# A graph attention layer on one core: the rows stage's DMA, beta's rows and the last head rearranged

## The chip, the core and the metric

One NeuronCore of a Trainium2 chip runs the whole program. The time is the device time of one execution in microseconds. Three runs of the kernel before took 1551.43 to 1557.17 us, median 1554.37. In the text PE is TensorE, DVE VectorE, ACT ScalarE, POOL GpSimd and SP SyncE; SP issues most DMAs and computes nothing.

## The reference

One layer of graph attention over 8 batches of 2048 nodes with 256 features, 4 heads of 64, and an adjacency of integers (0 or an edge type 1 to 5; in the data drawn here 0 or 1):

```
h = relu(layernorm(x)); h_h = h @ W[h]                          per head
weight[i,j] = leaky_relu(a_src[h,t]·h_h[i] + a_dst[h,t]·h_h[j])  where adj[i,j] = t+1, slope 0.01
attention = softmax(weight over j), -1e9 where adj[i,j] = 0
o = relu(attention @ h_h + bias) + h_h
out = x + (o - mean(o)) / sqrt(var(o) + 1e-6) * gamma + beta     mean and var over the head's 64
```

The kernel computes it for edges of type 1 with products of exponentials in place of a softmax matrix. A leaky relu has two branches, so exp(weight) is a product of a term of i and a term of j in either branch, and which branch holds is one bit per pair: the comparison of the score of i with minus the score of j. At the end the kernel checks that this shortcut was allowed (no other edge types, values in range). If not, a general path computes everything again; with this data it is skipped.

## The kernel before, in words

The program has five blocks one after the other, with a barrier of all engines between two of them.

**Setup** (`setup_block`, L172): SP loads the weights, batch 0 of x, the attention vectors, bias, gamma and beta broadcast to 128 partitions (L208), and batch 1 of x (L210), and waits for the three broadcasts. DVE takes the statistics of batch 0 (L261).

**Rows** (`rows_block`, L269): for every batch b, 16 tiles of 128 nodes. It is a software pipeline in slots: each engine has its own straight list of what it does in slot t of 16 (ACT) or r of 8 (the others), and work on a tile lags behind by a written number of slots, over the batch's end if need be. In a slot:

- ACT normalizes a tile of x (`norm`, L478), copies h from PSUM into `haug` (L487), the turned scores into `scoreT` (L496), takes exponentials (L506, L509) and the high halves of the tables (`split_hi`, L519), and in slot 14 takes the square root of the variances of the next batch (`take_deviation`, L470), for which the last mean and variance must be done.
- PE turns the normalized tiles (L550), multiplies them by the weights (L561, four PSUM buffers, each free when DVE has copied its scores), and computes the scores once more, turned (L570).
- DVE copies the turned tiles out of PSUM (L636), copies the scores (L653), builds the tables (`make_uv`, L664), and for the next batch takes statistics (`take_stats`, L606) in slots 2, 3, 4, 4 and aggregates them (`take_mean_var`, L612) in slots 3, 4, 5, 5; slot 6 inverts the deviation (L620).
- POOL subtracts the high half for the low halves of the tables (L384) and issues casts of the adjacency (`cast_unit`, L780: int32 in DRAM to a byte per pair in DRAM), one in each of batches 0 to 4.
- SP loads the next x (L403) when the norm of the batch that held the buffer is over, stores h (L416), scores (L420), turned scores (L423), the tables in four parts (L409) and the sums of h (L440), each behind its own wait, in the order of the code. In the last two batches it turns cast units by a transposing DMA (L785) and loads what the next block wants first.

`all_batches` (L344) writes batches 0 and 1 out, puts batches 2 to 5 in a loop of two iterations (two batches in the body), and writes 6, 7 and a tail out. This holds for SP, ACT, PE and DVE; POOL's list has no loop. `STORES` (L43) counts the stores of rows of a batch that a wait counts: h, scores, turned scores.

**Edges** (`edges_block`, L789): 32 heads (8 batches of 4), each in 4 passes of 512 target nodes. For the next head ACT compares 16 tiles of scores (L1000) and so makes the bits; DVE masks the bits with the turned adjacency (L1130, L1136), combines PSUM with the factors of i (`evacuate`, L1152; `fold`, L1162), and does the head's normalization, nine wide operations spread over the passes of the next two heads (L1174 to L1226). ACT copies half of PSUM (`copy_v`, L1011) and squares (L1022). PE does 128 accumulated products per pass (L1088 to L1096). SP loads tables, scores, h and y ahead; POOL issues one cast when the head before has been centred (L889), five units ahead of the turning. y starts as x plus beta: for batch 0 DVE adds beta; for the others SP writes 2048 rows of beta to DRAM once, from the input beta (L951, in the second head of batch 0), SP copies x to a scratch in DRAM (`copy_x`, L919), POOL adds the beta rows there by an accumulating DMA (L771), and SP loads the sum as y.

After the last turn DVE finishes the last two heads in order (L1293 to L1311), each operation over all 16 tiles, and SP stores the last batch's y in one DMA of 2 MB (L980) and waits for it.

**Verdict** (`verdict_block`, L1314): DVE reduces the collected adjacency bytes (L1327), POOL reduces that and the extreme scores over partitions (L1344, L1347), DVE compares and writes the verdict (L1330 to L1339). **General** (`general_block`): reads the verdict and does nothing here.

## Time and profile before

| | us |
|---|---|
| median of 3 runs | 1554.37 |
| the profiled execution's own time | 1553.65 |
| its span | 1551.6 |
| PE busy | 1378.5 |
| DVE busy | 1436.2 |
| ACT busy | 1301.6 |
| POOL busy | 170.4 |

All times in the rows are microseconds from the start of the span. Engine busy times overlap, and a busy PE is one whose matmuls are in flight. Columns of the views: a timeline row has start, length, engine, line, operation, result <- operands, shape, count, and in brackets the idle time just before and what released it. `DMA_DIRECT2D` on SPq or POOLq is the issue, not the transfer. A row of windows has the window, its length, then busy time and number of instructions of PE, its weight load (PEld), DVE, ACT and POOL, the granted TensorE clock (1.00 is 2.4 GHz, 0.50 is 1.2), the mean busy share of the 16 DMA engines, and GB/s. A row of waits has who waited for whom, total, times and longest. A row of DMA issues has the count, KB each and the median time from issue to landing.

### The profile page before, as it was taken

The numbers are of one execution on the slowest core, as the hardware profiler recorded it, in microseconds if no ns is written. First come the engines' busy times: TensorE is split into PE (matmuls) and PEld (weight loads), VectorE is DVE, ScalarE is ACT, GpSimd is POOL, SyncE is SP. The second block draws the span as 40 slices with busy tenths as digits, with TensorE's granted clock in tenths as the row PEclk, the third lists the DMA queues.
The fourth block names the chain that finished last, engine by engine and source line by source line (L and its number), as shares of the span: only waits on it lengthen the run. The fifth ranks groups of instructions, "written<-read, shape, count | busy, mean of one in ns | idle before, by whom it ended". The sixth has DMA issues, their size and how long they took to land. (4 is left out here: it accounts for less than half of the span.)

```text
span 1551.6 us, 44187 instructions
## 1 busy us (share of the span) xinstructions
PE 1378.5 (89%) x18864; PEld 1221.9 (79%) x18864; DVE 1436.2 (93%) x2519; ACT 1301.6 (84%) x1231; POOL 170.4 (11%) x125
## 2 busy tenths in 40 slices
PE   4989889738699999999999999999999999999990
PEld 3544454438599999999999899999999999998990
DVE  3989788977599999999999999999999999999994
ACT  2878788669599999999999999999999999999910
POOL 0444455610000000000000000000000000000000
PEclk9999999959799999999999999999999999999995
DMA  7799989994949886967888699769886976955001
GB/s 153 194 303 285 277 283 312 313 266 112 121 86 202 209 250 123 210 190 215 166 166 238 151 199 194 244 113 192 219 248 127 212 192 193 183 142 197 30 2 55
DMA packets 219938, 293.44 MB, mean 189 GB/s; under 512 B 147384, under 2 KB 149824, under 8 KB 207168
## 3 DMA queue, kind: packets, MB, share of 16 engines
q1 hardware_dynamic: 215280, 242.39, 50.6%
q0 software_dynamic: 4464, 48.24, 25.8%
q8 instruction: 149, 2.44, 0.6%
q14 instruction: 45, 0.37, 0.1%
HBM read 284.58 MB, written 138.16 MB: 272 GB/s over the span
## 5 line engine op out<-in xcount | busy, mean ns | idle before, releaser
L1088 PE MATMUL m_ps<-uv,mask 128*128 128x130 f16 x8192 | 1053.9, 222 | 47.3 <-DVE other L1136 32.5
L1000 ACT ACTIVATE bits<-s_row,neg_now 128x2048 int8<-128x2048 f32 x502 | 972.8, 1996 | 8.0 <-DMA s_row<-score_cols 3.9
L1096 PE MATMUL m_ps<-uv,other 128*128 128x130 f16 x7168 | 910.6, 223 | 1.9 <-issue 1.9
L1088 PEld LDWEIGHTS m_ps<-uv,mask 128*128 128x128 fp8e4 x8192 | 815.1, 100 | 76.0 <-issue 76.0
L1096 PEld LDWEIGHTS m_ps<-uv,other 128*128 128x128 fp8e4 x7168 | 706.3, 99 | 3.0 <-issue 3.0
L1130 DVE TENSOR_TENSOR mask<-bits,at 128x1024 int32<-128x1024 int32 x256 | 311.4, 1217 | 0.3 <-ACTq L1057 0.2
L1136 DVE TENSOR_TENSOR other<-mask,at 128x768 int32<-128x768 int32 (+1 forms) x256 | 277.7, 1085 | 0.0
L1093 PE MATMUL m_ps<-uv,at 128*128 128x130 f16 x1024 | 206.9, 224 | 0.0
L1091 PE MATMUL m_ps<-minus_v,mask 128*128 128x130 f16 x1024 | 206.6, 223 | 0.0
L561 PE MATMUL h_ps<-wx,normed_t 128*128 128x296 f32 x512 | 150.4, 440 | 29.6 <-DVE score L653 29.6
L1152 DVE SCALAR_TENSOR_TENSOR v_part<-m_ps,rho_now,v_part 128x130 f32<-128x130 f32 x512 | 144.5, 345 | 31.8 <-ACT v_part L1011 31.8
L384 POOL TENSOR_TENSOR tables<-whole,tables 128x1040 f16<-128x1040 f32 x64 | 143.8, 2249 | 146.4 <-ACT tables L519 146.4
L561 PEld LDWEIGHTS h_ps<-wx,normed_t 128*128 128x128 f32 x512 | 97.8, 201 | 59.6 <-DVE score L653 22.7
L664 DVE TENSOR_TENSOR whole<-haug,uv_exp 128x520 f32<-128x520 f32 x128 | 130.3, 1058 | 0.0
L1011 ACT ACTIVATE v_part<-m_ps 128x520 f32<-128x520 f32 x128 | 75.6, 591 | 61.4 <-PE m_ps L1096 61.3
L780 POOL DMA_DIRECT2D edge_pairs<-adj_dram x32 | 16.6, 519 | 985.3 <-DVE o L1196 981.5
L1082 PE MATMUL m_ps<-lone,eps_row 1*128 1x260 f16 x512 | 78.9, 273 | 37.6 <-ACT minus_v L1017 32.4
L1091 PEld LDWEIGHTS m_ps<-minus_v,mask 128*128 128x128 fp8e4 x1024 | 102.8, 100 | 0.0
L1093 PEld LDWEIGHTS m_ps<-uv,at 128*128 128x128 fp8e4 x1024 | 102.1, 100 | 0.0
L1143 DVE TENSOR_TENSOR any_edge<-any_edge,at 128x512 int32<-128x512 int32 x128 | 87.7, 685 | 0.0
L519 ACT ACTIVATE tables<-whole 128x1040 f16<-128x1040 f32 x64 | 69.9, 1092 | 16.8 <-DVE whole L664 16.2
L1082 PEld LDWEIGHTS m_ps<-lone,eps_row 1*128 1x128 bf16 x512 | 38.0, 93 | 57.5 <-issue 40.7
(88 smaller groups left out, 1038.2 us busy)
## 6 DMA issues: line engine op xcount, KB each, us to landing
uv_rows<-tables SPq DMA_DIRECT2D x32, 1040.0 KB, 8.0
uv<-uv_rows SPq DMA_DIRECT2D x32, 1040.0 KB
edge_pairs<-adj_dram POOLq DMA_DIRECT2D x32, 1024.0 KB, 14.7
s_row<-score_cols SPq DMA_DIRECT2D x32, 1024.0 KB, 8.4
h_rows<-haug SPq DMA_DIRECT2D x8, 2080.0 KB
h_own<-h_rows SPq DMA_DIRECT2D x8, 2080.0 KB, 18.3
xt<-x_dram SPq DMA_DIRECT2D x8, 2048.0 KB, 10.0
out_dram<-y SPq DMA_DIRECT2D x8, 2048.0 KB, 7.5
```

Of the source, the lines that this page charges most:

```text
L384: nc.gpsimd.tensor_tensor(half_of(r, 1), whole_of(r), half_of(r, 0), ALU.subtract).then_inc(lo_done, 1)
L561: last = nc.tensor.matmul(h_ps[t % 4][:, 0:DIM + PROJ], normed_t[t // 4 % 2][:, k, t % 4 * P:(t % 4 + 1) * P], wx[:, k, :], start=k == 0, ...
L664: nc.vector.tensor_tensor(whole[t // 2 % WHOLES][:, :, t % 2, :].rearrange("p h (k e) -> p h k e", k=2), haug[q][:, t, :, :].unsqueeze(2). ...
L1000: one = nc.scalar.activation(of_node(bits[q][:].bitcast(I8), j), s_row[q][:], ACT.Sign, scale=-1.0, bias=neg_now[q][:, j:j + 1])
L1082: nc.tensor.matmul(sums[:, it, 0:2 * COLS], eps_row[:], lone[q][:].rearrange("o k l e -> o (k l e)"), start=True, stop=False)
L1088: nc.tensor.matmul(sums[:, it, 0:COLS], tile_of(mask[u % 2], j, it), uv[q][:, j, 0:COLS], start=False, stop=False)
L1091: nc.tensor.matmul(sums[:, it, COLS:2 * COLS], tile_of(mask[u % 2], j, it), minus_v[q][:, j, :], start=False, stop=False)
L1093: nc.tensor.matmul(sums[:, it, COLS:2 * COLS], tile_of(at[u], j, it), uv[q][:, j, COLS:2 * COLS], start=False, stop=False)
L1096: last = nc.tensor.matmul(sums[:, it, COLS:2 * COLS], tile_of(other[u % 2], j, it), uv[q][:, j, COLS:2 * COLS], start=False, stop=j == til ...
L1130: nc.vector.tensor_tensor(half_words(mask[u % 2], m), mine, half_words(at[u], m), ALU.bitwise_and).then_inc(masks_done, 1)
L1136: nc.vector.tensor_tensor(half_others(other[u % 2], m), half_others(mask[u % 2], m), half_others(at[u], m), ALU.bitwise_xor).then_inc(othe ...
L1152: last = nc.vector.scalar_tensor_tensor(out=v_part[u % 2][:, it, :], in0=sums[:, 0:COLS], scalar=rho_now[:, UNIT_TILES * u + it, h:h + 1], ...
```

## The change

- Scores are stored only turned; the store of rows of scores and its DRAM tensor go, `STORES` is 2, and the general path reads the turned ones.
- x is loaded in halves with a semaphore each: the second half of the next batch where the whole was loaded, the first half of the batch after the next as soon as half of this batch has been normalized.
- `all_batches` writes all batches out; there is no loop.
- DVE takes statistics for the next batch in slots 0, 1, 2, 3 and aggregates them in slots 1, 2, 3, 4.
- POOL issues four casts in the rows block and the fifth at the start of the edges block, just ahead of the one issued there already.
- Beta's rows are written from the broadcast copy in SBUF.
- The last head is finished in two halves of 8 tiles, its y stored in two halves; the head before it is finished first. The reduction of the adjacency bytes moves from the verdict block into this stretch of DVE, and POOL's reductions to the end of its list in the edges block.

The diff, cut to its core:

```diff
-STORES = 3
+STORES = 2
+def load_x_half(sp, x_rows, xt, x_loaded, b, q, m):
+    tiles = xt[q].shape[1]
+    half = tiles * P // 2
+    rows = slice((2 * b + m) * half, (2 * b + m + 1) * half)
+    sp.dma_start(tile_pairs(xt[q][:, m * tiles // 2:(m + 1) * tiles // 2, :]), in_pairs(x_rows[rows, :])
+                 ).then_inc(x_loaded[q][m], 16)
...
-        def all_batches(engine, slots_of_batch):
...
+        def all_batches(slots_of_batch):
+            for b in range(batches + 1):
+                slots_of_batch(b, b % 2)
...
                 def slots(b, q):
-                    if b < CASTS_AHEAD:
+                    if b < slots_of_batch:
                         cast_unit(nc, pool, adj_rows, edge_dram, edge_cast, b, q)
...
-                    wait_apart(sp, e_copied, done(tiles * b + tiles - 1), passed)
-                    sp.dma_start(in_pairs(score_dram[rows, :]), tile_pairs(score[q][:])
-                                 ).then_inc(rows_stored[q], 16)
                     wait_apart(sp, sT_copied, done(groups * b + groups - 1), passed)
...
-                    if not (is_at(b, 0) or is_at(b, batches - 1) or is_at(b, batches)):
+                    if 0 < b < batches - 1:
                         wait_apart(sp, normed_done, done(tiles * b - 1), passed)
-                        load(b + 1, 1 - q)
+                        load_x_half(sp, x_rows, xt, x_loaded, b + 1, 1 - q, 1)
...
                         store_uv(b - 1, 1)
                         store_sum(b - 1)
+                    if b < batches - 2:
+                        wait_apart(sp, normed_done, done(tiles * b + tiles // 2 - 1), passed)
+                        load_x_half(sp, x_rows, xt, x_loaded, b + 2, q, 0)
...
                             for g in range(groups):
-                                if r == min(g + 2, 4):
+                                if r == g:
                                     take_stats(b + 1, 1 - q, 4 * g)
-                                if r == min(g + 3, 5):
+                                if r == g + 1:
                                     take_mean_var(b + 1, 4 * g)
...
                     if n > 0:
                         pool.wait_ge(centred, done(n - 1))
+                    if n == 0:
+                        cast_unit(nc, pool, adj_rows, edge_dram, edge_cast, slots, slots % 2)
...
+                pool.wait_ge(byte_done, 1)
+                nc.gpsimd.partition_all_reduce(most[:].rearrange("p a h -> p (a h)"),
...
-                        flat = beta.rearrange("h e -> (h e)").rearrange("(o n) -> o n", o=1)
-                        sp.dma_start(betas_dram[:, :], flat.to_broadcast([span, DIM])).then_inc(betas_filled, 16)
+                        sp.dma_start(betas_dram.rearrange("(p t) c -> p t c", p=P),
+                                     beta_b[:].unsqueeze(1).to_broadcast([P, tiles, DIM])).then_inc(betas_filled, 16)
...
                 invert_deviation(n - 1)
                 scale(n - 1)
+                times_gamma(n - 1, batches - 1, HEADS - 2)
+                add_to_y(n - 1, batches - 1, HEADS - 2)
+                last_half(0)
+                evacuate(passes - 2, batches - 1, slots - 2, HEADS - 1)
                 fold(passes - 2, n, slots - 2)
...
+                last_variance(0)
+                dve.wait_ge(checked, done(passes - 1))
+                nc.vector.tensor_reduce(byte[:], any_edge[:].bitcast(U8), axis=AX.XY, op=ALU.max
+                                        ).then_inc(byte_done, 1)
+                last_sum(0)
                 evacuate(passes - 1, batches - 1, slots - 1, HEADS - 1)
                 fold(passes - 1, n, slots - 1)
...
+                last_half(1)
+                last_variance(1)
+                last_sum(1)
```

`last_half(m)` is the reciprocal, the weighting, bias, relu plus h, the sum and the centring of 8 tiles; `last_variance(m)` the sum of squares, `last_sum(m)` the reciprocal, scaling, gamma and the addition to y. ACT does `last_square(0)`, the last `copy_v`, `last_deviation(0)`, `last_square(1)`, `last_deviation(1)` in this order.

## Rows read from the trace of the kernel before

**Rows 1.** The page: its head, and the instruction queue of its third part.

```profile
span 1551.6 us, 44187 instructions
...
q8 instruction: 149, 2.44, 0.6%
```

**Rows 2.** Busy time by engine, window 191.5 to 225.3 us: one batch, the sixth.

```profile
191.50:225.30 33.80, 29.31 (x113) 17.02 (x112) 31.55 (x107) 27.66 (x60) 17.88 (x8) 0.95 0.78 274
```

**Rows 3.** Waits of VectorE, 46.6 to 300 us: total us, times, longest.

```profile
DVE normed_t L636 <- PE t_ps L550: 17.0, 11, 3.7
DVE score L653 <- ACT haug L487: 7.3, 15, 1.5
DVE stats L606 <- DMA xt<-x_dram: 6.3, 2, 4.3
```

**Rows 4.** Timeline of SyncE, batch 2: start us, us, what, [idle before <- releaser].

```profile
92.36 7.98 SPq L420 DMA_DIRECT2D score_rows<-score  x1
```

**Rows 5.** Timeline of VectorE at the starts of batches 4 and 5.

```profile
163.22 0.42 DVE L636 TENSOR_SCALAR_CACHE_REDUCE normed_t<-t_ps 128x256 f32<-128x256 f32 x1 [3.71 <-PE t_ps L550]
...
198.66 0.41 DVE L636 TENSOR_SCALAR_CACHE_REDUCE normed_t<-t_ps 128x256 f32<-128x256 f32 x1
```

**Rows 6.** Timeline of PE at the start of batch 4.

```profile
157.63 0.60 PE L550 MATMUL t_ps<-ident,normed 128*128 128x128 f32 x4
```

**Rows 7.** Timeline of VectorE, slots 4 and 5 of batch 1.

```profile
74.33 2.67 DVE L606 BATCH_NORM_STATS2 stats<-xt 128x6 f32<-128x256 f32 x8
...
77.82 1.29 DVE L664 TENSOR_TENSOR whole<-haug,uv_exp 128x520 f32<-128x520 f32 x2
```

**Rows 8.** Timeline of PE, the same slots.

```profile
77.93 3.61 PE L561 MATMUL h_ps<-wx,normed_t 128*128 128x296 f32 x8 [3.25 <-DVE score L653]
```

**Rows 9.** ScalarE's line 470: what its idle time waited for, in all.

```profile
  DVE mean_var L612: 20.8, 6
```

**Rows 10.** Waits of VectorE, 260 to 300 us.

```profile
DVE normed_t L636 <- PE t_ps L550: 5.8, 5, 3.1
```

**Rows 11.** DMA issues: count, KB each, median us to landing.

```profile
edge_pairs<-adj_dram POOLq DMA_DIRECT2D x32, 1024.0 KB, 14.7
...
out_dram<-y SPq DMA_DIRECT2D x8, 2048.0 KB, 7.5
...
betas<-L_gnn_ln_beta_dram SPq DMA_DIRECT2D x1, 2048.0 KB, 36.0
```

**Rows 12.** Timeline of ScalarE, second head's first comparisons.

```profile
337.95 3.90 ACT L1000 ACTIVATE bits<-s_row,neg_now 128x2048 int8<-128x2048 f32 x2 [3.90 <-DMA s_row<-score_cols]
```

**Rows 13.** Timeline of SyncE, the last store.

```profile
1532.36 0.39 SPq L931 DMA_DIRECT2D out_dram<-y  x1
```

**Rows 14.** Busy time by engine, window 400 to 405 us.

```profile
400.00:405.00 5.00, 0.00 (x0) 0.00 (x0) 0.00 (x0) 0.00 (x0) 0.00 (x0) 0.50 1.00 63
```

**Rows 15.** Timeline of PE in the hole.

```profile
408.31 0.29 PE L1088 MATMUL m_ps<-uv,mask 128*128 128x130 f16 x1 [14.13 <-issue]
```

**Rows 16.** Timeline of VectorE in the hole.

```profile
412.63 1.14 DVE L1152 SCALAR_TENSOR_TENSOR v_part<-m_ps,rho_now,v_part 128x130 f32<-128x130 f32 x4 [12.92 <-ACT v_part L1011]
```

**Rows 17.** Timeline of GpSimd: casts of three successive heads.

```profile
398.88 0.50 POOL L780 DMA_DIRECT2D edge_pairs<-adj_dram  x1 [76.17 <-DVE o L1196]
453.31 0.50 POOL L780 DMA_DIRECT2D edge_pairs<-adj_dram  x1 [53.94 <-DVE o L1196]
...
489.50 0.52 POOL L780 DMA_DIRECT2D edge_pairs<-adj_dram  x1 [34.66 <-DVE o L1196]
```

**Rows 18.** Timeline of VectorE, the last head and the verdict.

```profile
1516.39 1.13 DVE L1152 SCALAR_TENSOR_TENSOR v_part<-m_ps,rho_now,v_part 128x130 f32<-128x130 f32 x4 [1.77 <-ACT v_part L1011]
...
1526.64 1.22 DVE L1202 TENSOR_REDUCE stat<-scaled 128x16 f32<-128x1024 f32 x1 [1.12 <-ACT scaled L1022]
...
1539.88 2.29 DVE L1327 TENSOR_REDUCE byte<-any_edge 128x1 f32<-128x2048 uint8 x1 [7.61 <-PEq L877]
1546.22 0.17 DVE L1330 TENSOR_SCALAR good<-column 128x4 f32<-128x4 f32 x1 [4.05 <-POOL top_byte L1347]
```

More of the change, by code:

```diff
@@ L128, in build @@
         column = sb(keep, "column", [P, HEADS], F32)
+        byte = sb(keep, "byte", [P, 1], F32)
+        top_byte = sb(keep, "top_byte", [P, 1], F32)
+        most = sb(keep, "most", [P, 3, HEADS], F32)
         extremes = sb(keep, "extremes", [P, 3, HEADS], F32)
@@ L165, in build @@
                     h_dram, uv_dram, scoreT_dram, hsum_dram, eps_row, bias_b, gamma_b, beta_b,
-                    rho, neg_d, eps, any_edge, turned, beta, xb_dram, betas_dram, ahead, stored)
-        verdict_block(nc, sb, ps, sem, extremes, any_edge, verdict, column)
+                    rho, neg_d, eps, any_edge, extremes, byte, top_byte, most, turned, beta, xb_dram, betas_dram, ahead, stored)
+        verdict_block(nc, sb, ps, sem, top_byte, most, verdict, column)
         general_block(nc, sb, ps, sem, batches, tiles, all_tiles, x_rows, adj_rows, out_rows, h_dram,
-                      score_dram, scoreT_dram, ident32, bias_b, gamma_b, beta_b, eps, verdict)
+                      scoreT_dram, ident32, bias_b, gamma_b, beta_b, eps, verdict)
 def setup_block(nc, sb, ps, sem, W, a_src, a_dst, bias, gamma, beta, wx, eps_row, ident32,
@@ L369, in _ @@
                     pool.sem_inc(one, START)
[L370 removed]
+                for one in (*x_loaded[0], *x_loaded[1], *rows_stored, *uv_stored, sum_stored, *at_loaded):
                     pool.sem_inc(one, 16 * START)
@@ L400, in _ @@
             def _(sp):
-                def load(b, q):
-                    rows = in_pairs(x_rows[bass.ds(at(b) * span, span), :])
-                    sp.dma_start(tile_pairs(xt[q][:]), rows).then_inc(x_loaded[q], 16)
                 def store_uv(b, g):
@@ L790, in edges_block @@
                 h_dram, uv_dram, scoreT_dram, hsum_dram, eps_row, bias_b, gamma_b, beta_b,
-                rho, neg_d, eps, any_edge, turned, beta, xb_dram, betas_dram, ahead, stored):
+                rho, neg_d, eps, any_edge, extremes, byte, top_byte, most, turned, beta, xb_dram, betas_dram, ahead, stored):
     span = tiles * P
@@ L979, in _ @@
                     head_window(batches - 1, h, True)
-                store_y(batches - 1)
-                sp.wait_ge(y_stored, 16 * (START + batches))
+                for m in (0, 1):
+                    rows = slice(batches * span - (2 - m) * span // 2, batches * span - (1 - m) * span // 2)
+                    sp.wait_ge(y_done, done(heads - 1 + m))
+                    sp.dma_start(in_pairs(out_rows[rows, :]),
+                                 tile_pairs(y[:, m * tiles // 2:(m + 1) * tiles // 2, :])).then_inc(y_stored, 16)
+                sp.wait_ge(y_stored, 16 * (START + batches + 1))
             @block.scalar
@@ L1310, in _, with verdict_block @@
[L1310 to L1314 removed]
+                last_half(1)
+                last_variance(1)
+                last_sum(1)
+def verdict_block(nc, sb, ps, sem, top_byte, most, verdict, column):
     with ExitStack() as s:
[L1317 to L1319 removed]
@@ L1402, in _ @@
                         sp.wait_ge(y_stored, 16 * n + 16)
-                        for to, row in ((edge, adj_rows), (source, score_dram), (x_own, x_rows)):
+                        for to, row in ((edge, adj_rows), (x_own, x_rows)):
                             sp.dma_start(to[:], row[rows, :]).then_inc(own_loaded, 16)
+                        with nc.allow_non_contiguous_dma(reason="only in the general path"):
+                            sp.dma_start(source[:], scoreT_dram[:, rows].rearrange("c p -> p c")
+                                         ).then_inc(own_loaded, 16)
                         sp.dma_start(by_head(h_own), h_dram[rows, :].rearrange(
```

140 lines of the change are left out of this document (82 added, 58 removed).

## The prediction

> **What bounds the kernel now.** I read the page first: a span of 1551.6 us, and an instruction queue that fetched 149 packets of 2.44 MB together [rows 1]. That is 16 KB a packet; I use it below. The chain of waits covers only the last 12 us, so everything before comes from windows and timelines. Four places matter.
>
> The rows stage runs from 24 to 317 us. One undisturbed batch takes 33.80 us, and VectorE is busy for 31.55 of them [rows 2]: VectorE sets the pace, with PE (29.3) and ScalarE (27.7) close behind. Between 46.6 and 300 us VectorE waits 17.0 us for transposes, 7.3 for ScalarE's copies and 6.3 for x to arrive [rows 3]. These 30.6 us are the most that this stage can give without less VectorE work.
>
> The second is the start of the edge stage, the third a hole from 394 to 412 us, the fourth the end, where one engine after the other works alone. In the rest of the edge stage VectorE, ScalarE and PE all stand at 9 tenths and the change touches nothing.
>
> **The rows stage, step by step.**
>
> *x in halves.* Half of a batch's x is asked for half a batch earlier. The 6.3 us of waiting for x [rows 3] go: the first half is loaded over half a batch early, and the second, asked for when the whole was, has half the bytes before it. Two of its quarters are needed one or two slots earlier than now, so the second half could be late instead: between 0 and 6.3 back. I take 0, since the score store that stood in the same queues goes too.
>
> *Scores stored only turned.* The eight stores of 320 KB in 160-byte rows go; one kept SyncE's queue for 7.98 us [rows 4], and the stores of the tables wait behind it. No compute engine waits for such a store in the trace, so by itself this is worth 0; it is what keeps x on time. The cover is the lag of the tables by nearly a batch; were that gone, the 8 us would appear in each batch.
>
> *No loops.* At the loop's back edge VectorE begins batch 4's first copy at 163.22 after 3.71 us of idling. The trace blames the transposes, but PE did those from 157.63 on, and they take 0.60 us; at the start of batch 5, where nothing jumps, the same copy at 198.66 waits for nothing [rows 5, 6]. So the 3.7 us are the jump. I count 3.7. The Trainium skill, Advanced Engine Details and Errata, section Control Flow Timing, gives a compare-and-branch about 108 ns; by that the term would be 0.1 us and the sum 3.6 us smaller. The row speaks against it here, and the row decides.
>
> *Statistics spread.* Now slot 4 holds a lump of 2.67 us of statistics for the next batch, and the aggregates come in slot 5; PE meanwhile waits 3.25 us for scores and then runs its eight products in 3.61 us; ScalarE waits for the mean and variance, 20.8 us in 6 batches [rows 7 to 9]. After the change each of slots 0 to 3 holds one quarter and the last aggregate is done in slot 4. VectorE executes the same instructions, so its 31.6 us remain. What can go is its idling that the late aggregate and PE's late start cause: 30.6 less 6.3 (x), less 3.7 (jump), less 5.8 from 260 us on, in the last batch, which has no next one [rows 10], so 14.8 us. Bounds: 0, if the waits only change places, and 14.8. I take half, 7, because VectorE still stands behind PE in some slots and GpSimd's tensor operations will overlap it more.
>
> *Four casts instead of five in the stage.* The fifth is put with another behind the first passes. It frees DMA in batch 4, counted at 0.
>
> Rows stage: 6.3 + 3.7 + 7 = 17 us, between 8 and 25.
>
> **Start of the edge stage.** Two casts (1 MB written each, 14.7 us to land [rows 11]) are issued where one was. ScalarE waits 3.90 us for the second head's score row until 337.95 [rows 12] and then paces the first head, so whatever delays this row is paid in full. The two casts share one queue, the second behind the first, and the first is already there now. I take 0; the bounds are 0 and one third of a cast's 14.7, 5 us. Setup: two more DMA issues of about 0.4 us, as the one at the end [rows 13], before the broadcasts are waited for, one of them ahead of these: 0.5 us lost, at most.
>
> **Beta's rows.** At 375 us SyncE starts 2 MB read from one 1 KB row in DRAM and written 2048 times: 36.0 us to landing, where the store of y, also 2 MB and from SBUF, takes 7.5 [rows 11]. In these microseconds the DMA engines are full (1.00) and move only 63 GB/s [rows 14]. PE stands still for 14.13 us with nothing to wait for, and VectorE for 12.92 after it; GpSimd's casts, released once per head, stand 54.4 us apart (398.88 to 453.31) and 36.2 the next time [rows 15 to 17]. So this head costs 18.2 us too much. My reading: PE waits for its own instructions, 16 KB packets that queue behind the slow reads. With the source in SBUF the write should land in some 8 to 15 us and the hole close. I count 18; bounds 0 and 18.2. The copy of x is still issued right behind it, but in later batches it goes with a store and a load of y and no such hole exists.
>
> A page of the Trainium skill speaks against this. Runtime: NRT & Kernel Launch, section Instruction fetch mechanics, says that sequential fetch is hidden behind the issue floor. By that rule PE's 14 us are no fetch and may stay, and the sum would be 22 instead of 40. The trace shows a standstill in straight-line code without a releaser, which the rule doesn't foresee. It is the first rival below.
>
> **The end.** Now VectorE finishes the last two heads almost by itself. The store of y is issued at 1532.36 [rows 13] and has landed by 1539.9; only then come the byte maximum (2.29 us), GpSimd's reduction over partitions, and at 1546.22 the first of seven verdict operations [rows 18]. After the change the byte maximum lies in the time of ScalarE's square root, GpSimd's reduction beside the last half head, and half of y is stored early. VectorE's own chain grows: +2.3 for the byte maximum; nine wide operations of 1.22 us and a gap each become two of 0.7 (two of 520 elements took 1.29 [rows 7]), +1.3; second reciprocals +0.5; of the 1.77 and 1.12 us of waits [rows 18] some 1.8 filled. So y's last half is issued at about 1532.4 + 2.3 = 1534.7. Half a store lands in 3.75 (half of 7.5) to 7.5; I take 5.5, nearer the middle: 1540.2. The verdict starts at 1540.3 instead of 1546.2: 5.9 us, of which I take 5.5. Bounds 3 and 7.5. If GpSimd's reduction were not covered, its 4 us would be back.
>
> **Sum.** 17 + 18 + 5.5 - 0.5 = 40 us. The profiled execution took 1553.65 us (span 1551.6): 1553.65 - 40 = 1513.7. It stands 0.7 us below the median of the runs, 1554.37, so I say 1514. About 0.5%, some 8 us, is what can be told from no change.
>
> **Rivals.**
> - *The hole at 394 us stays* (PE's standstill is not beta's doing, or the write from SBUF is as slow, so that the change doesn't do what it says). For: the same 2048 pieces of 1 KB, and the copy of x behind them. Against: 63 GB/s beside 7.5 us for as many bytes of y [rows 11, 14]. Time: 1514 + 18 = 1532. Chance 0.13.
> - *Only the named waits go in the rows stage*: x's and the jump's 10 us, and the statistics move VectorE's waits to other slots. For: 31.55 us of VectorE work against a period of 33.80 [rows 2]. Time: 1521. Chance 0.2.
> - *The whole 14.8 us go* and the end gives 7: 1514 - 7.8 - 1.5 = 1505. For it: PE's 3.25 us of waiting and its slow products behind it would both vanish [rows 8]. Chance 0.14.
> - *Slower*: the rows stage becomes straight-line code, fetched in 16 KB packets through DMA engines that are nearly full there. PE alone has some 235 matrix instructions in a batch [rows 2], so a packet or so for each. If a fetch is held up as at 394 us, 14.1 us each, three of them eat the gain and four give 1514 + 56.5 = 1570. Against: batches 0, 1, 6 and 7 are straight-line now and show no such hole, and the queues get emptier. Chance 0.02.
>
> **How the numbers follow.** The forecast has 0.5, and 0.01 is left for gains that are all small. The range goes from 1497 (every bound at its best: 25 + 18.2 + 7.5 = 50.7, and a few microseconds for work that I hold constant) to 1533, which takes in the first rival and the casts' 5 us on the second. Faster by over 0.5%: all but the last rival and the leftover, 0.97; within 0.5% 0.01; slower 0.02.
>
> **What would show it.** In the profile after: no row of over 2 us for VectorE before the first copy of batch 4; no wait for x; ScalarE's wait before its square root of the deviations near 1 us instead of 3.5; batches of 32 to 33 us and the edge stage's first bits at about 304 instead of 321; beta's rows landed in under 15 us, no PE standstill over 3 us, and casts 36 to 37 us apart from the second on; the first verdict operation 5 to 6 us nearer to the last store's issue plus 7.5. The prediction is wrong if the hole stays, if batches still take 34 us, or if ScalarE's wait for the second score row passes 9 us.

## The result and the profile after

The change makes the kernel faster, by half of what was forecast: a median of 1533.4 us (1533.03 to 1533.9, 4 runs) against 1555.1 for the kernel before on the same chip, a ratio of 0.9863, 95% interval 0.9844 to 0.9883. That is 21.7 us instead of 40, and 1533.4 lies just outside the range of 1497 to 1533. The profiled execution took 1533.9 us and its span is 1532.1. From the page of the kernel after, its head, busy times and the instruction queue:

```profile
span 1532.1 us, 43698 instructions
...
PE 1370.7 (89%) x18864; PEld 1216.1 (79%) x18864; DVE 1451.6 (95%) x2530; ACT 1302.9 (85%) x1233; POOL 167.9 (11%) x125
...
q8 instruction: 150, 2.46, 0.6%
```

Six marks in both traces cut the span. The first bits of the edge stage start at 321.28 and now at 318.26. The casts of the second and third head are GpSimd's [rows 17], now at 406.80 and 442.99. "Last variance" is the end of VectorE's sum of squares of the head before the last, 1510.68 and now 1500.23. The first verdict operation starts at 1546.22 [rows 18] and now at 1529.19.

| stretch | before | after | difference | forecast |
|---|---|---|---|---|
| start to first bits | 321.28 | 318.26 | -3.0 | -17 + 0.5 |
| to the cast of the second head | 77.60 | 88.54 | +10.9 | 0 |
| to the cast of the third head | 54.43 | 36.19 | -18.2 | -18 |
| to the last variance | 1057.37 | 1057.24 | -0.1 | 0 |
| to the first verdict operation | 35.54 | 28.96 | -6.6 | -5.5 |
| to the end of the span | 5.38 | 2.91 | -2.5 | 0 |
| sum | 1551.6 | 1532.1 | -19.5 | -40 |

So the two middle readings held, and two steps failed: the rows stage gave 3 us, not 17, and the first head, costed at nothing, lost 10.9.

**Rows stage after.** One undisturbed batch by engine (us, then busy time of each engine, granted clock, DMA share, GB/s), to be held against [rows 2]:

```profile
185.30:220.80 35.50, 29.95 (x118) 16.75 (x117) 33.60 (x108) 28.13 (x60) 17.16 (x9) 1.00 0.70 249
```

The period went up from 33.80 to 35.50 us. VectorE is busy for 33.60 us instead of 31.55, with one instruction more in the count. Its waits in this batch are 1.8 us (2.1 before). VectorE's waits in the whole stage (total us, times, longest), against [rows 3], show that the waits forecast to go did go:

```profile
DVE score L656 <- ACT haug L490: 11.1, 13, 1.5
DVE stats L609 <- DMA xt<-x_dram: 1.4, 2, 0.8
DVE normed_t L639 <- PE t_ps L553: 1.3, 1, 1.3
```

13.8 us are left of 30.6. In the same window VectorE's busy time grew from 222.04 to 238.72 us. Not all of that is slower work, since the window holds some more of it (119 table products in the records against 116). VectorE's groups that changed in the undisturbed batch (busy us, mean ns of one), first of the kernel before:

```profile
L664 DVE TENSOR_TENSOR whole<-haug,uv_exp 128x520 f32<-128x520 f32 x16 | 15.9, 1032 | 0.0
...
L702 DVE TENSOR_SCALAR neg_d<-score 128x64 f32 x1 | 0.2, 213 | 0.0
```

and of the kernel after:

```profile
L667 DVE TENSOR_TENSOR whole<-haug,uv_exp 128x520 f32<-128x520 f32 x17 | 19.7, 1194 | 0.0
...
L705 DVE TENSOR_SCALAR neg_d<-score 128x64 f32<-128x64 f32 x1 | 1.0, 972 | 0.0
```

The table product takes 162 ns more on average, 2.6 us in 16, and the small `neg_d` goes from 0.2 to 1.0 us, with the same shapes. (The sums of groups count overlaps of neighbours twice, so they don't add up to the 2.05 us.)

**First head after.** ScalarE's wait for the second head's score row, against [rows 12]:

```profile
345.91 15.25 ACT L1018 ACTIVATE bits<-s_row,neg_now 128x2048 int8<-128x2048 f32 x8 [14.88 <-DMA s_row<-score_cols]
```

14.88 us instead of 3.90; the prediction had written that it is wrong if this wait "passes 9 us". It is. DMA by 5 us (us, engines, granted clock, share, GB/s):

```profile
323.00:328.00 5.00, 0.00 (x0) 0.00 (x0) 5.00 (x6) 5.00 (x4) 0.00 (x0) 0.50 1.05 131
328.00:333.00 5.00, 1.02 (x4) 0.42 (x4) 4.83 (x6) 2.25 (x3) 0.00 (x0) 0.50 1.07 172
333.00:338.00 5.00, 4.05 (x44) 4.08 (x45) 5.00 (x6) 0.00 (x0) 0.00 (x0) 0.57 0.72 110
338.00:343.00 5.00, 5.00 (x89) 5.00 (x87) 3.56 (x4) 0.00 (x0) 0.00 (x0) 1.00 1.03 138
343.00:348.00 5.00, 5.00 (x82) 4.64 (x80) 0.00 (x0) 2.09 (x2) 0.00 (x0) 1.00 0.96 372
```

The clock of 0.50 at first is TensorE's lower level, 1.2 GHz; in this trace it has no matrix work from 300 us until these first passes. It shows 0.50 here in the variant without the second cast as well.

**The hole is gone.** GpSimd's casts in the heads that had it, against [rows 17]:

```profile
406.80 0.50 POOL L783 DMA_DIRECT2D edge_pairs<-adj_dram  x1 [85.96 <-DVE o L1227]
442.99 0.50 POOL L783 DMA_DIRECT2D edge_pairs<-adj_dram  x1 [35.69 <-DVE o L1227]
...
479.18 0.52 POOL L783 DMA_DIRECT2D edge_pairs<-adj_dram  x1 [34.66 <-DVE o L1227]
```

36.2 us apart from the second on; beta's rows land in 15.8 us instead of 36.0 [rows 11], and PE's longest wait from 385 to 420 us is 2.1 us.

**The end.** VectorE (start, us, tiles, idle before):

```profile
1510.39 2.27 DVE L1383 TENSOR_REDUCE byte<-any_edge 128x1 f32<-128x2048 uint8 x1
1512.59 0.19 DVE L1362 RECIPROCAL stat<-stat 128x8 f32<-128x8 f32 x1
...
1521.02 0.69 DVE L1354 TENSOR_REDUCE stat<-scaled 128x8 f32<-128x512 f32 x1 [0.69 <-ACT scaled L1089]
1522.07 0.20 DVE L1362 RECIPROCAL stat<-stat 128x8 f32<-128x8 f32 x1 [0.37 <-ACT stat L1094]
...
1523.76 0.69 DVE L1372 TENSOR_TENSOR y<-y,scaled 128x512 f32<-128x512 f32 x1
1529.19 0.17 DVE L1403 TENSOR_SCALAR good<-column 128x4 f32<-128x4 f32 x1 [4.74 <-PEq L881]
```

The byte maximum lies before the first half's reciprocal. GpSimd's reductions start at 1512.90 and 1513.71, long before they are needed, and after the byte maximum VectorE's only idle times are 0.69 and 0.37 us for ScalarE and 4.74 us for the last store.

### The profile page after: what moved, and what is told of

The parts are those of the page before. It is cut to its first block and busy times, and to the rows that moved or that the text cites. A ratio compares the mean times of both kernels' runs of the same rounds, so it can differ in the third digit from the quotient of the medians.

```text
span 1532.1 us, 43698 instructions
## 1 busy us (share of the span) xinstructions
PE 1370.7 (89%) x18864; PEld 1216.1 (79%) x18864; DVE 1451.6 (95%) x2530; ACT 1302.9 (85%) x1233; POOL 167.9 (11%) x125
## 5 line engine op out<-in xcount | busy, mean ns | idle before, releaser
L1119 PE MATMUL m_ps<-uv,mask 128*128 128x130 f16 x8192 | 1052.5, 222 | 32.9 <-DVE other L1167 32.8
L564 PE MATMUL h_ps<-wx,normed_t 128*128 128x296 f32 x512 | 142.5, 422 | 27.9 <-DVE score L656 27.8
L1183 DVE SCALAR_TENSOR_TENSOR v_part<-m_ps,rho_now,v_part 128x130 f32<-128x130 f32 x512 | 144.3, 344 | 23.9 <-ACT v_part L1029 23.9
L387 POOL TENSOR_TENSOR tables<-whole,tables 128x1040 f16<-128x1040 f32 x64 | 139.8, 2186 | 148.4 <-ACT tables L522 148.3
L667 DVE TENSOR_TENSOR whole<-haug,uv_exp 128x520 f32<-128x520 f32 x128 | 141.6, 1146 | 0.0
L564 PEld LDWEIGHTS h_ps<-wx,normed_t 128*128 128x128 f32 x512 | 93.2, 192 | 58.3 <-DVE normed_t L639 35.0
## 6 DMA issues: line engine op xcount, KB each, us to landing
edge_pairs<-adj_dram POOLq DMA_DIRECT2D x32, 1024.0 KB, 14.1
```

The source lines that it names most:

```text
L387: nc.gpsimd.tensor_tensor(half_of(r, 1), whole_of(r), half_of(r, 0), ALU.subtract).then_inc(lo_done, 1)
L564: last = nc.tensor.matmul(h_ps[t % 4][:, 0:DIM + PROJ], normed_t[t // 4 % 2][:, k, t % 4 * P:(t % 4 + 1) * P], wx[:, k, :], start=k == 0, ...
L667: nc.vector.tensor_tensor(whole[t // 2 % WHOLES][:, :, t % 2, :].rearrange("p h (k e) -> p h k e", k=2), haug[q][:, t, :, :].unsqueeze(2). ...
L1119: nc.tensor.matmul(sums[:, it, 0:COLS], tile_of(mask[u % 2], j, it), uv[q][:, j, 0:COLS], start=False, stop=False)
L1183: last = nc.vector.scalar_tensor_tensor(out=v_part[u % 2][:, it, :], in0=sums[:, 0:COLS], scalar=rho_now[:, UNIT_TILES * u + it, h:h + 1], ...
```

## The experiments

Ten kernels ran. Each was timed in three rounds beside the kernel before on its chip, whose median was 1551.95, 1552.31 or 1552.46 us; a ratio is to that one. Line numbers shift a little with the edits. The theories are named as in the quoted texts.

### The statistics back in their old slots

```
-                                if r == g:
+                                if r == min(g + 2, 4):
                                     take_stats(b + 1, 1 - q, 4 * g)
-                                if r == g + 1:
+                                if r == min(g + 3, 5):
                                     take_mean_var(b + 1, 4 * g)
```

> The changed kernel with the statistics of the next batch back in slots 2, 3, 4, 4 (aggregates 3, 4, 5, 5), all else as changed. Theory A (the earlier slots push VectorE's table products into the time in which GpSimd's own tensor operations run, and both slow down): a steady batch goes from 35.5 us back to about 33.9, VectorE's table product from 1136 ns mean to about 1040, and the kernel from 1533.4 to about 1525. Theory B (the added time of a batch comes from the straight-line code or from x in halves): batches stay at 35.5 us and the time at 1533.

Measured: 1529.02 us (1528.1 to 1529.4), ratio 0.985 [0.9833, 0.9866]. The first bits start at 312.24, 6.0 us before those of the change, 9.0 before those of the kernel before. One undisturbed batch:

```profile
174.00:208.40 34.40, 30.65 (x116) 17.25 (x116) 31.93 (x108) 27.74 (x60) 17.64 (x9) 0.95 0.72 257
```

The period is 34.4 instead of 35.5 us and VectorE's busy time 31.93 instead of 33.60; table products take 1062 ns on average in this batch and `neg_d` 210 ns. So spreading the statistics is a loss. ScalarE's waits for the mean and variance (21.4 us, 20.8 before [rows 9]) and VectorE's for transposes (15.4 us) are all back, and the stage is faster with them. Theory A was right in sign and too large in size: it said 8.4 us, and the stage gave 6.0. By the ratios, each to the kernel before on its own chip, the gain is 2.0 us and the intervals overlap; by the spans it is 5.8, and the same edit on top of the next one is worth 5.0 in medians (1522.94 to 1517.94).

### The fifth cast one head later

```
-                    if n == 0:
+                    if n == 1:
                         cast_unit(nc, pool, adj_rows, edge_dram, edge_cast, slots, slots % 2)
```

> The changed kernel with the fifth cast issued one head later (with the cast of the second head) instead of at the start of the edge stage. Theory A (the second cast takes DMA time from the second head's score row, for which ScalarE waits): that wait goes from 14.9 us back to about 4 and the kernel from 1533.4 to about 1522.5. Theory B (the row is late because of the loads of h and y behind it, which the cast does not change): the wait stays near 15 us and the time at 1533.

Measured: 1522.94 us (1522.34 to 1523.47), ratio 0.9809 [0.9792, 0.9825]; span 1521.7, 10.4 below the change's. ScalarE's waits from 318 to 420 us:

```profile
ACT bits L1018 <- DMA s_row<-score_cols: 4.0, 1, 4.0
```

and the first three of the same 5 us pieces:

```profile
323.00:328.00 5.00, 0.00 (x0) 0.00 (x0) 5.00 (x6) 5.00 (x4) 0.00 (x0) 0.50 1.04 131
328.00:333.00 5.00, 1.02 (x4) 0.42 (x4) 4.83 (x7) 2.36 (x3) 0.00 (x0) 0.50 0.73 152
333.00:338.00 5.00, 3.94 (x40) 3.97 (x41) 5.00 (x7) 2.92 (x2) 0.00 (x0) 0.54 1.01 401
```

Theory A holds. The 10.9 us are the second cast's: ScalarE's wait is shorter by just that without it, the span by 10.4. While casts are in flight the DMA moves only 110 to 172 GB/s, at shares of 0.72 to 1.07; without the second cast it moves 401 from 333 us on. From 318 to 350 us, the packets of one cast took 32.9% of the time of 16 engines, and those of two 63.3%: 9.7 us more of all of them. The row's landing follows the last cast's: 322.0 + 13.0 = 335.0 beside a cast landing at 319.3 + 14.2 = 333.5 here, and 322.0 + 23.9 = 345.9 beside 319.7 + 26.0 = 345.7 in the change. In the kernel before it was 324.4 + 13.5 = 337.9 beside 322.2 + 14.2 = 336.4.

Why it follows is seen in the packets. In the change, in the window 334.5 to 342.9 us, with the second cast in flight (packets, MB, share of the time of 16 engines; q0 is GpSimd's queue, q1 SyncE's):

```profile
q0 software_dynamic: 48, 0.79, 86.8%
q1 hardware_dynamic: 48, 0.39, 11.5%
```

and in the variant without it, in the window 332.5 to 335 us, just after its one cast:

```profile
q1 hardware_dynamic: 270, 1.02, 99.6%
q0 software_dynamic: 12, 0.00, 0.3%
```

48 packets of either queue: the row does get through beside the cast, one packet for one packet. But a cast's packet holds its engine for 2.43 us (86.8% of 16 times 8.4 us, by 48) and carries 16 KB, and one of the row holds it for 0.32 us and carries 8 KB. The row's 1024 KB are 128 such packets, 8 for each engine. Beside two casts, each of four packets an engine, nearly every one waits behind a packet of 2.43 us; by these figures I estimate up to 8 times 2.43, 19.4 us, of the 23.9 that the row took. Beside one cast the rest of the row goes by in the 2.5 us of the second view, before it lands at 335.0. The Trainium skill, DMA: Bandwidth & Descriptors, section Queues, rings and completion order, says that an engine takes turns between queues packet by packet. The trace agrees, 48 to 48.

### Beta's rows alone, in the kernel before

```
-                        flat = beta.rearrange("h e -> (h e)").rearrange("(o n) -> o n", o=1)
-                        sp.dma_start(betas_dram[:, :], flat.to_broadcast([span, DIM])).then_inc(betas_filled, 16)
+                        sp.dma_start(betas_dram.rearrange("(p t) c -> p t c", p=P),
+                                     beta_b[:].unsqueeze(1).to_broadcast([P, tiles, DIM])).then_inc(betas_filled, 16)
```

> The kernel before with one edit: beta's rows are written from SBUF. Theory A (the slow reads of one row starve PE's instruction fetch): PE's standstill of 14.1 us goes, the casts of the second and third head are 36.2 us apart instead of 54.4, and the kernel goes from 1555 to about 1537. Theory B (the standstill belongs to the copy of x or to the place in the code): it stays and the time is 1555.

Measured: 1534.91 us (1534.57 to 1537.0), ratio 0.9886 [0.987, 0.9903], 17 us, as theory A has it. GpSimd's casts:

```profile
400.29 0.50 POOL L780 DMA_DIRECT2D edge_pairs<-adj_dram  x1 [76.24 <-DVE o L1196]
436.66 0.50 POOL L780 DMA_DIRECT2D edge_pairs<-adj_dram  x1 [35.88 <-DVE o L1196]
...
472.86 0.52 POOL L780 DMA_DIRECT2D edge_pairs<-adj_dram  x1 [34.67 <-DVE o L1196]
```

36.4 and 36.2 us apart where they were 54.4 and 36.2, beta's rows landed in 13.1 us, and PE has no wait in the window of the old hole. One source was exchanged, with as many bytes written in the same pieces: the read of one 1 KB row 2048 times made the hole. That PE stood still for want of instructions is not proved, since the packets don't say for which engine they are, but their times speak for it. Both kernels fetch 149 packets in all. In the kernel before, the instruction queue moves none from 374 to 405.9 us, then one in the window 405.9 to 408.3, and PE goes on at 408.31 [rows 15]:

```profile
q8 instruction: 1, 0.02, 2.6%
```

With the source in SBUF it moves two from 385 to 400 us, where PE has no wait:

```profile
q8 instruction: 2, 0.03, 0.8%
```

### The loop alone removed, in the kernel before

```
-            for q in (0, 1):
-                slots_of_batch(q, q)
-            if steps > 2:
-                with engine.Fori(1, steps - 1) as i:
...
-            slots_of_batch(batches, 0)
+            for b in range(batches + 1):
+                slots_of_batch(b, b % 2)
```

> The kernel before with one edit: no loop in the rows stage. Theory A (the jump back costs VectorE 3.7 us once): VectorE's 3.71 us before batch 4's first copy go and the kernel takes about 1551.5. Theory B (the jump hides behind other waits, or straight-line code is fetched late): no gain, 1555, or a loss.

Measured: 1545.62 us (1543.87 to 1548.24), ratio 0.9958 [0.9943, 0.9972]. The 3.71 us before batch 4's first copy [rows 5] are gone:

```profile
157.12 2.45 DVE L656 TENSOR_TENSOR whole<-haug,uv_exp 128x520 f32<-128x520 f32 x2
159.49 0.41 DVE L628 TENSOR_SCALAR_CACHE_REDUCE normed_t<-t_ps 128x256 f32<-128x256 f32 x1
```

but VectorE's waits in the stage are

```profile
DVE normed_t L628 <- PE t_ps L542: 12.4, 12, 1.7
DVE stats L598 <- DMA xt<-x_dram: 9.9, 2, 5.1
DVE score L645 <- ACT haug L479: 3.7, 10, 0.6
```

with 9.9 us for x instead of 6.3. The x that VectorE waits for until 174.02 us was asked for at 152.34, before the place of the jump, as in the kernel before (152.39, wait until 175.22). So it came only 1.2 us earlier for a VectorE that was 3.7 us ahead. The first bits gain only 1.8 us (319.45). The kernel gained 6.3 us against 1551.95, more than theory A's 3.7, and the rest of it lies elsewhere: the hole is 2.1 us shorter (52.35 between the casts, PE's standstill unchanged at 14.3), and from the first verdict operation to the end of the span it takes 2.94 us instead of 5.38.

### Old slots and late cast together

The edit is the first two together.

> The changed kernel with both repairs: statistics in slots 2, 3, 4, 4 and the fifth cast one head later. If the two are independent, the gains add: 1533.4 - 4.4 - 10.5 = 1518.5. If the earlier end of the rows stage meets a busier DMA, less is gained, 1521 or more.

Measured: 1517.94 us (1517.42 to 1518.8), ratio 0.9775 [0.9757, 0.9794]; span 1516.6. First bits at 313.36, wait for the row 3.8 us. The two gains nearly add: the spans give 5.8 and 10.4 alone, 15.5 together.

### GpSimd's subtraction cut down, early and old slots

GpSimd's subtraction that makes the low halves of the tables works on one row of 65 numbers instead of 16 of them on each partition. The low halves in the tables stay zero, so the output leaves out their part. With the change's slots, and then with the old ones:

```
+                nc.gpsimd.memset(tables[:], 0.0)
...
-                    nc.gpsimd.tensor_tensor(half_of(r, 1), whole_of(r), half_of(r, 0), ALU.subtract
-                                            ).then_inc(lo_done, 1)
+                    nc.gpsimd.tensor_tensor(half_of(r, 1)[:, 0, 0:1, :], whole_of(r)[:, 0, 0:1, :],
+                                            half_of(r, 0)[:, 0, 0:1, :], ALU.subtract).then_inc(lo_done, 1)
```

> The changed kernel, but GpSimd subtracts only one row of 65 numbers per pair of tiles instead of the low halves of the whole tables (these are filled with zeros once, so the output leaves the low halves out). Theory A (VectorE's table products are slowed by GpSimd's tensor operations beside them): the product's mean falls from 1136 ns to the 650 of an undisturbed one, a steady batch from 35.5 us to 31 or less, and the first bits of the edge stage come some 35 us earlier than at 318. Theory B (the products are slow for another reason, such as ScalarE's or the DMAs' use of SBUF): the mean stays near 1.1 us.

> The same with the statistics back in slots 2, 3, 4, 4 as well. Theory A (the early statistics cost time because they move table products beside GpSimd's operations): without these operations the slots no longer matter or the early ones win, so this is as long as the kernel with the early ones and no low halves, or up to 6 us longer. Theory B (the early slots cost VectorE time by their order alone): this one is again about 6 us shorter at the first bits of the edge stage.

Measured: 1514.92 us (1511.76 to 1517.98), ratio 0.9763 [0.974, 0.9786], and 1510.74 (1510.22 to 1511.07), ratio 0.9728 [0.971, 0.9746]. One undisturbed batch with the change's slots:

```profile
174.20:203.10 28.90, 28.78 (x118) 16.59 (x117) 25.98 (x109) 27.55 (x59) 3.63 (x9) 1.00 0.86 306
```

and with the old slots:

```profile
173.90:204.90 31.00, 29.02 (x117) 16.65 (x117) 26.60 (x108) 27.44 (x59) 2.70 (x8) 1.00 0.80 286
```

This is the test that settles the rows stage. Without the subtraction the change's slots make the quicker batch, 28.9 against 31.0 us, as the prediction argued; with it they make the slower one, 35.5 against 34.4. The sign turns with one instruction of another engine. GpSimd's work costs VectorE 33.60 - 25.98 = 7.6 us of busy time a batch in the change's slots and 31.93 - 26.60 = 5.3 in the old ones. VectorE's two groups over 46.6 to 300 us, with the change's slots and no subtraction:

```profile
L668 DVE TENSOR_TENSOR whole<-haug,uv_exp 128x520 f32<-128x520 f32 x126 | 81.9, 692 | 0.0
...
L706 DVE TENSOR_SCALAR neg_d<-score 128x64 f32<-128x64 f32 x8 | 1.7, 210 | 0.0
```

692 and 210 ns, against 1136 and 799 in the change. The first bits start at 287.54 us with the change's slots and at 287.74 with the old ones. Theory B of the second text, 6 us in favour of the old slots at this mark, is out, and theory A holds; its other number, first bits 35 us earlier than at 318, came to 30.7. The quicker batch doesn't show at the mark because transfers set the pace at the end: from 262 to 287 us the DMA engines' share is 1.03 to 1.07 in both. Before that, two batches with the change's slots took 36.88 and 34.14 us, with 10.9 us of VectorE waiting for x in the stage; two with the old slots took 35.78 and 31.97. The totals can't tell the theories apart: the medians put the old slots 4.2 us ahead, which theory A did not expect, the profiled spans only 0.6 (1509.9 and 1509.3). Where the rest of the 4.2 us is stays open.

### A middle layout

```
-                                if r == g:
-                                    take_stats(b + 1, 1 - q, 4 * g)
                                 if r == g + 1:
+                                    take_stats(b + 1, 1 - q, 4 * g)
+                                if r == g + 2:
                                     take_mean_var(b + 1, 4 * g)
```

with the cast one head later.

> The changed kernel with the fifth cast one head later and the statistics in slots 1, 2, 3, 4, aggregated in slots 2, 3, 4, 5: one quarter a slot as in the change, one slot later. If it is the missing lump that costs (evenly spread statistics keep VectorE beside GpSimd in every slot), it is as slow as with slots 0 to 3, 1523. If it is the earliness (the work in slots 0 and 1), it comes near the kernel with the old slots, 1518.5.

Measured: 1519.18 us (1517.86 to 1520.52), ratio 0.9783 [0.9763, 0.9802]. Batches of 34.8 us, between the two; ScalarE waits 14.1 us for the mean and variance, also between. Against the old slots with the same cast (1517.94) this can't be told apart, and it is 3.8 us better than the change's slots with the same cast (1522.94). So by the text's own test it is the earliness that costs, not the missing lump. In one undisturbed batch, 184.8 to 219.6 us:

```profile
L667 DVE TENSOR_TENSOR whole<-haug,uv_exp 128x520 f32<-128x520 f32 x16 | 16.0, 1041 | 0.0
...
L705 DVE TENSOR_SCALAR neg_d<-score 128x64 f32<-128x64 f32 x1 | 1.0, 975 | 0.0
```

The products are as quick as with the old slots (1062), and only `neg_d` stays as slow as in the change. (Over the whole stage the means are 1085 and 1010 ns.)

### The last head whole, the byte maximum early

The combination with `last_half`, `last_variance`, `last_sum` and ScalarE's parts replaced by the whole head's functions of before, and one store:

```
-                for m in (0, 1):
...
-                sp.wait_ge(y_stored, 16 * (START + batches + 1))
+                store_y(batches - 1)
+                sp.wait_ge(y_stored, 16 * (START + batches))
...
-                last_half(0)
...
```

> The kernel with both repairs (1517.9 us), but the last head whole again and its y stored in one DMA; only the byte maximum and GpSimd's reductions stay moved ahead (the maximum between the last two copies out of PSUM, where VectorE waited 1.77 us). Theory A (nearly all of the end's 6.6 us is GpSimd's reduction and the byte maximum leaving the last chain; halves of y give back in VectorE time what they save in the store): within 1.5 us of 1517.9. Theory B (the half store carries the gain): 3 us or more slower, 1521.

Measured: 1519.24 us (1518.83 to 1520.14), ratio 0.979 [0.9767, 0.9813]. From the last variance, as defined above (1484.15), to the first verdict operation (1513.63) it takes 29.48 us, against 28.93 with halves and 35.54 in the kernel before. The early byte maximum and reductions are worth 6.1 us, the halves 0.55. By the medians the halves are worth 1.3 us, which the two ratios don't tell from nothing; either way theory A holds.

### All five casts in the rows stage

```
-                    if b < slots_of_batch:
+                    if b < CASTS_AHEAD:
                         cast_unit(nc, pool, adj_rows, edge_dram, edge_cast, b, q)
...
-                    if n == 0:
-                        cast_unit(nc, pool, adj_rows, edge_dram, edge_cast, slots, slots % 2)
```

with the old slots of the statistics.

> The changed kernel with the statistics in the old slots and all five casts in the rows stage as before. Theory A (the fifth cast costs nothing in either the rows stage or a head later): 1518, like the kernel with both repairs, and the second score row is waited for 4 us. Theory B (the fifth cast's DMA time in batch 4 makes x late again): waits for x of 2 to 4 us in the rows stage, 1521.

Measured: 1517.99 us (1517.19 to 1519.07), ratio 0.9782 [0.9758, 0.9805]. No wait for x, the row waited for 3.9 us, first bits at 312.76. Theory A again: the fifth cast costs nothing in the rows stage, where the change took it from, and some 10.5 us where it was put. This kernel and the combination are the fastest of those with full output, both at 1518 us, with ratios of 0.978 against the change's 0.986 and spans 16.5 and 15.5 us below its own. They beat both kernels.

## Why two steps of the prediction failed and the others held

**Waits for x and the jump (forecast 10, less 0.5 for the setup).** Right together: with the statistics in their old slots the stage ends 9.0 us earlier than before and VectorE never waits for x. Each alone is less sure than the prediction made it: without the loop alone, the stage gained 1.8 of the 3.7 us and waited 3.6 us more for x. The two had to go together, which the prediction's "the first half is loaded over half a batch early" covered. The Trainium skill's 0.1 us for a branch (Advanced Engine Details and Errata, section Control Flow Timing) was rightly set aside: the 3.71 us row vanished with the loop.

**Statistics spread (forecast 7, bounds 0 and 14.8).** This is the first step that failed: measured a loss of 6.0. The sentence that failed is "VectorE executes the same instructions, so its 31.6 us remain". It executes the same instructions, and they take 33.6. The prediction even named the cause, "GpSimd's tensor operations will overlap it more", and gave it no price; and the lower bound of 0 excluded a loss without a reason. The stage's bounds, "between 8 and 25", don't follow from its terms either: with x's 6.3 us back and nothing for the statistics the sum is 3.7, near the 3.0 that were measured. The timelines show how it comes about. In the change, GpSimd (start, us, idle before)

```profile
215.06 2.09 POOL L387 TENSOR_TENSOR tables<-whole,tables 128x1040 f16<-128x1040 f32 x1 [3.78 <-ACT tables L522]
219.53 2.08 POOL L387 TENSOR_TENSOR tables<-whole,tables 128x1040 f16<-128x1040 f32 x1 [2.37 <-ACT tables L522]
```

and VectorE:

```profile
216.52 1.80 DVE L667 TENSOR_TENSOR whole<-haug,uv_exp 128x520 f32<-128x520 f32 x2
...
219.83 2.96 DVE L667 TENSOR_TENSOR whole<-haug,uv_exp 128x520 f32<-128x520 f32 x2
...
223.61 1.29 DVE L667 TENSOR_TENSOR whole<-haug,uv_exp 128x520 f32<-128x520 f32 x2
```

Two products beside nothing take 1.29 us (223.61). Two that begin 0.30 us after a subtraction take 2.96, and that subtraction ends at 221.61: the first product stands for most of it. In the kernel with the old slots, GpSimd

```profile
211.53 2.08 POOL L387 TENSOR_TENSOR tables<-whole,tables 128x1040 f16<-128x1040 f32 x1 [2.37 <-ACT tables L522]
```

and VectorE:

```profile
210.96 2.66 DVE L609 BATCH_NORM_STATS2 stats<-xt 128x6 f32<-128x256 f32 x8
...
214.45 1.29 DVE L667 TENSOR_TENSOR whole<-haug,uv_exp 128x520 f32<-128x520 f32 x2
```

the lump of eight statistics, 2.66 us, lies right over the subtraction of 2.08, undisturbed, and the products after it take 1.29. The statistics were cover for GpSimd. They need not be a lump for that: the middle layout has none and products of 1041 ns. What counts is which of VectorE's instructions stand beside a subtraction. A product reads two operands in SBUF, a statistic one. The Trainium skill, SBUF — State Buffer, section Who interferes with whom, says just that: an operation of VectorE with two SBUF inputs, or a tensor_scalar in a two-port mode, excludes GpSimd's reads for the length of an instruction, and the later one stands still. The trace agrees: 2.96 against 1.29 us, and 692 ns for a product on average when the subtraction is cut down. The longest single product took 2598 ns and the shortest 680, so it stood for 1.9 us, nearly a whole subtraction of 2.08. It works the other way too: GpSimd's subtraction took up to 3.16 us. That `neg_d`, a tensor_scalar, suffers with 0.97 us instead of 0.21 would fit, but no run shows its mode.

The other half of the reasoning, which waits would go, held: ScalarE's 20.8 us for the mean and variance [rows 9] went. What the prediction did not ask is where the 14.8 us stood. Read again, the undisturbed batch of before has 2.1 us of waits in VectorE, all for ScalarE; the transposes' waits stood in the other batches. So little idling could be won in a steady batch, and 2.05 us of busy time were added to it. After, ScalarE waits 9.1 us for `shift` in 6 batches, the next in line.

**Four casts in the stage, two at the start of the edge stage (forecast 0, bounds 0 and 5).** The second step that failed: +10.9, shown by moving that one cast. "The second behind the first, and the first is already there now" took the second cast to be out of the row's way, since both share one queue. But the row takes turns with that queue, whatever stands in it, and each turn costs it 2.43 us; with two casts queued the turns last for the whole row, and it lands 23.9 us after its issue instead of 13.0. The bound of a third of 14.7 us was a share of bandwidth, where packets take turns and one queue's packet holds an engine over seven times as long as the other's. And the reason to move it was absent: in the rows stage it costs nothing.

**Beta's rows (forecast 18).** 18.2, and 18.1 alone in the kernel before. The rival that the hole stays is out. The Trainium skill (Runtime: NRT & Kernel Launch, section Instruction fetch mechanics) says that sequential fetch is hidden. The times of the instruction packets speak against that here (none for 31.9 us, then one just before PE goes on), without proving it. What is shown is that the slow read made the standstill.

**The end (forecast 5.5).** 6.6. Against the last variance the last store was forecast 24.0 us later and is issued 24.3 later; it lands in 4.4 us where 5.5 was taken, and that is most of the difference. Halving the head, which most of that working was about, is worth only 0.55 us in the traces: what the shorter store gives is nearly eaten by twice as many instructions.

**Not forecast:** 2.5 us between the first verdict operation and the end of the span. They come with the loop's removal alone in the kernel before, as did 2.1 us of the hole there. Whether by code that lies differently or by another cause wasn't tried.

**The rivals.** By its time alone, 1532, the first would pass for what happened, and it is wrong: the hole closed, and as many microseconds were lost elsewhere. "Only the named waits go", 1521, had the right idea of the rows stage, that the waits move to other slots, and missed the loss by 6 us; with the cast's 10.9 and the end's gains it gives 1521 + 6.0 + 10.9 - 1.1 - 2.5 = 1534.3. The slower case didn't come: no standstill by straight-line code appears, and 150 packets of instructions were fetched instead of 149. (Its "some 235 matrix instructions in a batch" are 113 + 112 = 225 in [rows 2].) Of the signs named, those for the jump, beta's rows, the casts and the end came out, the last with 6.6 us for 5 to 6; those for the batches (32 to 33 us, first bits at 304), x (1.4 us left) and the second score row did not. Of its three conditions for being wrong two came true: batches over 34 us, and over 9 us for the score row.

## What to carry to other kernels

Before moving work of the engine that sets the pace, lay its timeline beside GpSimd's: instructions that read one operand are cover for GpSimd's work, those that read two are not, and a busy time is constant only as long as nothing beside it moves. Price a moved DMA by the packets of whoever is waited for there: each may stand behind one of the moved transfer, so what counts is how long one of its packets holds an engine, not a share of bandwidth. And don't read a small DRAM row thousands of times to fill a buffer when a copy of it is in SBUF.

## What the runs showed of the hardware

- A write of 2 MB whose source is one 1 KB row in DRAM took 36.0 us and filled the DMA engines' time at 63 GB/s [rows 11, 14]; from SBUF the same write took 13.1 us in the kernel before and 15.8 in the change.
- GpSimd's subtraction costs VectorE 5.3 or 7.6 us of busy time in a batch of 34 to 36, by where it falls, though GpSimd is itself busy for only 17 to 18.
- The packets of one cast of 1 MB written take some 10 us of all 16 DMA engines, 2.43 us each. A load from another queue takes turns with them packet for packet (48 to 48), its own of 8 KB taking 0.32 us, so beside two casts 1 MB took 23.9 us to land, beside one 13.0.
- TensorE's granted clock is 1.00, its upper level of 2.4 GHz, all through the undisturbed batch of the change, and 0.95 on average with the old slots, before [rows 2] and in the experiment. PE's busy time there is 29.95 and 30.65 us. The slower batch has the higher clock.
